# A graph network's softmax pass: another order of ScalarE's stages, and VectorE's one-hots in four separate pieces

**Profile.** One profiled execution on the slowest core, in us unless ns is written; L12 is line 12 of the kernel. 1 busy time (PEld: TensorE's weight loads), 2 busy tenths in 40 slices (PEclk: granted clock), 3 DMA queues, 4 the chain that ended last, 5 costly groups with the idle time before them and its releaser, 6 DMA issues. The chain is left out here.

```text
span 6635.7 us, 90455 instructions
## 1 busy us (share of the span) xinstructions
PE 3195.3 (48%) x16373; PEld 2619.2 (39%) x16374; DVE 3341.2 (50%) x9947; ACT 1177.2 (18%) x4996; POOL 4421.3 (67%) x4899
## 2 busy tenths in 40 slices
PE   5666666764444444124444448544444484444441
PEld 4555555534444444113333335333333343333331
DVE  4666666656666666753333337433333343333334
ACT  1111111234444444200000004100000020000000
POOL 3777777547766667257777774677777617777773
PEclk9877778656666666555555558655555585555555
DMA  2111111112222222112112223212221142221221
GB/s 57 51 51 51 51 51 52 33 32 56 52 50 49 49 50 51 26 43 52 52 52 52 53 52 121 80 52 53 52 53 52 51 163 53 52 53 52 53 52 42
DMA packets 217041, 365.22 MB, mean 55 GB/s; under 512 B 102129, under 2 KB 133892, under 8 KB 216836
## 3 DMA queue, kind: packets, MB, share of 16 engines
q0 software_dynamic: 140800, 292.24, 17.4%
q1 hardware_dynamic: 72332, 69.45, 3.0%
q10 hardware_dynamic: 3704, 1.63, 0.1%
HBM read 301.82 MB, written 61.20 MB: 55 GB/s over the span
## 5 line engine op out<-in xcount | busy, mean ns | idle before, releaser
L880 PE MATMUL bank<-ring,member 128*128 128x128 f32 x5280 | 1362.3, 440 | 2162.4 <-DVE member L716 893.3
L707 POOL DMA_INDIRECT ring<-rel_table,row_numbers x1760 | 1668.4, 948 | 696.3 <-issue 453.1
L836 DVE TENSOR_TENSOR acc<-acc,bank 128x128 f32 x3520 | 1005.0, 286 | 2181.1 <-PE bank L880 1805.0
L880 PEld LDWEIGHTS bank<-ring,member 128*128 128x128 f32 x5280 | 1175.5, 328 | 2348.9 <-issue 1492.3
L970 POOL DMA_INDIRECT ring<-soft_table,row_numbers x880 | 853.9, 970 | 389.0 <-issue 266.6
L707 POOL DMA_INDIRECT ring<-in_x,row_numbers x880 | 858.2, 975 | 272.8 <-issue 254.3
L707 POOL DMA_INDIRECT ring<-gin_table,row_numbers x880 | 835.9, 950 | 273.4 <-issue 230.8
L1098 PE MATMUL bank<-ring,member 128*128 128x132 f32 x1760 | 427.6, 418 | 613.9 <-ACT member L1036 477.7
L1098 PEld LDWEIGHTS bank<-ring,member 128*128 128x128 f32 x1760 | 376.4, 311 | 633.4 <-issue 534.3
L716 DVE TENSOR_TENSOR member<-col,node 128x512 f32<-128x512 f32 x660 | 458.7, 695 | 43.6 <-issue 43.4
L687 ACT COPY row_numbers<-rel_row 128x4 int32 (+1 forms) x440 | 84.5, 193 | 2096.8 <-DMA ring<-rel_table,row_numbers 2085.7
(11 more groups left out here) (258 smaller groups left out, 4402.0 us busy)
## 6 DMA issues: line engine op xcount, KB each, us to landing
ring<-rel_table,row_numbers POOLq DMA_INDIRECT x1760
rel_table<-gin_nodes_rows SPq DMA_DIRECT2D x49, 512.0 KB, 2.6
rel_table<-rel_nodes_rows SPq DMA_DIRECT2D x49, 512.0 KB, 2.6
ring<-in_x,row_numbers POOLq DMA_INDIRECT x880
ring<-soft_table,row_numbers POOLq DMA_INDIRECT x880
ring<-gin_table,row_numbers POOLq DMA_INDIRECT x880
soft_table<-attn_nodes_rows SPq DMA_DIRECT2D x49, 68.0 KB, 1.6
ring<-soft_table SPq DMA_DIRECT2D x49, 64.0 KB, 2.0
```

Of the source, the lines that this page charges most:

```text
L707: pool.indirect_dma_start(out=K.ring[:, u.s * UNIT + k, 0:width], out_offset=None, in_=table, in_offset=bass.IndirectOffsetOnAxis(ap=K.row ...
L836: nc.vector.tensor_tensor(into, into, banks[u.s % 2][:, k * P:(k + 1) * P], ALU.add).then_inc(added, 1)
L880: last = nc.tensor.matmul(banks[u.s % 2][:, k * P:(k + 1) * P], K.member[:, u.s, k, :], K.ring[:, u.s * UNIT + k, 0:D], start=True, stop=True)
```

**Old kernel.**

| | before |
|---|---|
| time, median of 3 | 6654.48 us |
| profiled execution | 6637.46 us, span 6635.7 us |
| first and last gather of the softmax pass start at | 1434.6 and 2654.3 us |
| busy in the whole span: GpSimd, VectorE, TensorE, ScalarE | 4421.3, 3341.2, 3195.3, 1177.2 us |
| busy from 1800 to 2000 us: GpSimd, VectorE, TensorE, ScalarE | 135.00, 127.90, 93.01, 92.68 us |

**Reference program.**

```python
h = (x @ W).reshape(n, HEADS, C)
a_s = jnp.einsum('nhc,hc->nh', h, att_src)
a_d = jnp.einsum('nhc,hc->nh', h, att_dst)
e = jax.nn.leaky_relu(a_s[src] + a_d[dst], NEG_SLOPE)
m = jax.ops.segment_max(e, dst, num_segments=n)
p = jnp.exp(e - m[dst])
z = jax.ops.segment_sum(p, dst, num_segments=n)
alpha = p / (z[dst] + EPS_SOFTMAX)
msg = h[src] * alpha[:, :, None]
out = jax.ops.segment_sum(msg, dst, num_segments=n)
```

**Patch.** ScalarE's stages get other lags and another order: the staging of row numbers stays at lag 0 while all the others go one chunk back; the four widenings move from between the copies to behind the exponent; the 16 copies that keep the maxima are split in four groups of four between and behind them. VectorE's four one-hot pieces, made in a row at the end of a step, become four stages spread over the step.

```diff
--- before.py
+++ after.py
@@ -1013,13 +1013,15 @@
                                           node_own[:, bass.ds(registers[0][k], 1), :, :].rearrange("p a j h -> p (a j h)"))
                 last.then_inc(own_ready, 1)
 
-            def keep_peaks(u):
-
-                after(act, max_ready, u, per=3, upto=1)
-                for k in range(CHUNK):
-                    after(act, peak_kept, u, per=CHUNK, upto=k)
-                    nc.scalar.copy(K.peak[:, bass.ds(registers[0][k], 1), :].rearrange("p a h -> p (a h)"),
-                                   node_u[:, u.s % 2, k, TOPMOST, :]).then_inc(peak_kept, 1)
+            def keep_peaks(j):
+
+                def stage(u):
+                    after(act, max_ready, u, per=3, upto=1)
+                    for k in range(j * UNIT, (j + 1) * UNIT):
+                        after(act, peak_kept, u, per=CHUNK, upto=k)
+                        nc.scalar.copy(K.peak[:, bass.ds(registers[0][k], 1), :].rearrange("p a h -> p (a h)"),
+                                       node_u[:, u.s % 2, k, TOPMOST, :]).then_inc(peak_kept, 1)
+                return stage
 
             def copy_turned(j):
                 def stage(u):
@@ -1042,9 +1044,10 @@
                 nc.scalar.activation(power[:, u.s % 2, :], over[:, :], ACT.Exp).then_inc(exp_ready, 1)
 
             pipeline(act, N, R, 3, stages(
-                N, (0, rows), (3, widen(0)), (2, copy_scores), (3, widen(1)), (2, copy_starts), (3, widen(2)),
-                (2, copy_turned(0)), (3, widen(3)), (2, copy_turned(1)), (2, copy_own), (2, copy_turned(2)),
-                (2, copy_turned(3)), (1, inputs), (2, exponent), (2, keep_peaks)))
+                N, (0, rows), (3, copy_scores), (3, copy_starts), (3, copy_turned(0)), (3, copy_turned(1)), (3, copy_own),
+                (3, copy_turned(2)), (3, copy_turned(3)), (2, inputs), (3, exponent), (3, widen(0)), (3, widen(1)),
+                (3, keep_peaks(0)), (3, keep_peaks(1)), (3, widen(2)), (3, widen(3)), (3, keep_peaks(2)),
+                (3, keep_peaks(3))))
 
         @block.tensor
         def _(pe):
@@ -1225,13 +1228,14 @@
                         nc.vector.tensor_tensor(into, into, sum_of(j, k), ALU.add).then_inc(added, 1)
                 return stage
 
-            def members(u):
-                after(dve, widened, u, 2, per=PER_CHUNK)
-                for j in range(PER_CHUNK):
+            def members(j):
+                def stage(u):
+                    after(dve, widened, u, 2, per=PER_CHUNK, upto=j + 1)
                     nc.vector.tensor_tensor(
                         member_b[:, u.s % 2, j * UNIT:(j + 1) * UNIT, :], bcast(K.col[:, :], 1, UNIT),
                         K.node[:, bass.ds(u.at(CHUNK, j * UNIT), UNIT)].unsqueeze(2).broadcast_to([P, UNIT, P]),
                         ALU.is_equal).then_inc(member_ready, 1)
+                return stage
 
             nc.vector.memset(crest[:, 1, :, :], -FAR)
             nc.vector.memset(K.acc[:, :, :], 0.0)
@@ -1244,9 +1248,10 @@
 
 
             pipeline(dve, N, R, 3, stages(
-                N, (3, messages(0)), (3, messages(1)), (2, run_maxima), (3, rescale), (3, add(0)), (2, run_ends),
-                (3, messages(2)), (3, add(1)), (3, messages(3)), (2, peaks), (2, summits), (2, node_values),
-                (3, add(2)), (2, edges), (2, overs), (3, add(3)), (1, members)))
+                N, (3, messages(0)), (3, messages(1)), (2, run_maxima), (1, members(0)), (3, rescale), (3, add(0)),
+                (2, run_ends), (3, messages(2)), (3, add(1)), (3, messages(3)), (1, members(1)), (2, peaks),
+                (2, summits), (2, node_values), (3, add(2)), (1, members(2)), (2, edges), (2, overs), (3, add(3)),
+                (1, members(3))))
 
 
 ATTENTION, SOFTMAX, GIN, RELATIONS, LAST = range(5)
```

**Predicted.** The prediction took each softmax chunk's chain of VectorE, TensorE and ScalarE as the bound, not GpSimd. A level ScalarE half and +0.9 to +1.3 us in VectorE's were summed to about +0.9 us x 55 = +50 us: 6702 us, range 6605 to 6755.

**After the run.** The edit hardly moved the run time (+0.46%).

The changed kernel takes 6686.35 us (median of 6 runs, 6679.77 to 6691.55) against 6654.69 us before (6 runs, 6651.03 to 6664.23): a ratio of 1.0046, 95% interval 1.0033 to 1.0059, or 31.7 us more. The profiled execution took 6691.55 us, its span is 6689.8 us.

What follows compares the result with a forecast made beforehand.

Steps and rivals of the forecast that it cites:

- GpSimd is not the bound: Softmax pass: staging indices earlier only turns GpSimd's wait for them (87.2 us in 32 waits) into one for a ring slot.
- The half where VectorE sets the pace: Softmax chunk, running maximum to next exponent: VectorE busy nearly throughout, three one-hot pieces added, +0.9 to +1.3 us.
- the first piece: One-hot piece between running maximum and exponent: hides in the 1.1 us of register loads before the rescale.
- a little of the second: Second one-hot piece between running maximum and exponent: a little of it fills a wait for TensorE.
- the third paid in full: Third one-hot piece between running maximum and exponent: its whole length adds to the chunk; three pieces are 1.9 us.
- The half where ScalarE sets the pace: Softmax chunk, exponent to next running maximum: VectorE idles 4.3 us, the change is about level, -0.4 to +0.3 us.
- three more widenings ahead of the score copy: ScalarE after the exponent: four widenings of about 0.6 us each where one stood, some +1.7 us.
- the sums that no longer stand before the score transposes: TensorE's first sums, 2.12 us, now run during the kept maxima instead of ahead of the score transposes.
- the 16 kept maxima: ScalarE's copies between exponent and score copy: all 16 are still ahead of the score copy.
- the 8.94 us: TensorE before the change: its first sums started 8.94 us late, for a widened one-hot.
- The sum: Both halves of a softmax chunk together: about +0.9 us x 55 = +50 us.
- The rival: Earlier sums pull the first half forward, more than paying for one-hots: 1.3 us a chunk, -70 us, 6585 us; faster 0.24.

**Why the prediction was right.**

**What sets the time.** Main cause: three quarters of VectorE's one-hot work were moved out of a stretch in which VectorE idles into the stretch in which VectorE sets the pace. With the spread pieces alone the kernel took 54.0 us more than before; with ScalarE's order alone 28.9 us less; with both, 31.7 us more. The forecast was 6702 us, the measured time 6686.35, on the forecast side and for the forecast reason; one term was mis-sized (below). The forecast cut a chunk's period in two: from the start of the running maximum (VectorE) to the exponent (ScalarE), in which VectorE is busy nearly throughout, and from the exponent to the next running maximum, in which ScalarE sets the pace and VectorE idles.

**GpSimd is not the bound.** The prediction said that staging the indices earlier would only turn GpSimd's wait for them into a wait for a free slot of the ring that the rows are gathered into. It did: over the pass the first fell from 122.4 to 26.2 us and the second rose from nothing listed to 72.3 us. With the whole change but late staging, the stretch from the first gather to the next pass's was 1487.4 us, with early staging 1487.3. The copy of the scores, which reads the gathered rows, had to wait for them in only 4 of 55 chunks before and in 2 after. The Trainium skill, Perfetto Trace Analysis, section Identifying the Most-Contended Engine, would have the engine with the highest occupancy optimized first; in the stretch of 800 us that is GpSimd (542.47 us busy before, against 516.90 of VectorE), and here the measurement decides otherwise: starting its gathers earlier shortened nothing. What repeats is a chain of three engines through each chunk of 22.65 us, and each of them idles in part of it.

**The half where VectorE sets the pace (running maximum to exponent).** Forecast: +0.9 to +1.3 us a chunk, with the first piece hidden in the register loads, a little of the second in a wait for TensorE, and the third paid in full. Measured: +1.12 us, from 13.22 to 14.34, made of 0.20 for the first, 0.69 - 0.35 = 0.34 for the second, and 0.59 for the third. With ScalarE's new order and only the first piece left there, the kernel took 11.0 us more than with none, 0.2 us a chunk. The first piece is nearly hidden because the register load goes on while VectorE computes: it takes 1.10 us with or without the piece and only starts 0.22 us later. The order within one engine's list matters so much because an engine doesn't overtake: in the chunk that was read TensorE had the picked edges ready at 2021.14 us, yet VectorE took its one-hot at 2021.41 and their reduction at 2022.02. By the Trainium skill (PSUM — Partial Sum Buffer, section Engine vs sequencer instructions) the queues of ScalarE, VectorE and GpSimd are strictly first in, first out; the timeline agrees, with that reduction 0.59 us later on the mean of 45 chunks behind the piece in front of it.

**The half where ScalarE sets the pace (exponent to running maximum): the term that was mis-sized.** Forecast: about level, -0.4 to +0.3 us. Measured: -0.60 us with the whole change, -0.53 with ScalarE's new list alone. The two terms were +1.7 us for three more widenings ahead of the score copy, and -2.1 us for the sums that no longer stand before the score transposes. The second came as -1.83. The first was too large: the score copy came only 1.06 us later. Three more widenings cost 1.55 us and not 1.7, as one begins before the other ends (two take 1.03 us from start to start, at 0.61 us each). And the 16 kept maxima, put down as unchanged, took 5.15 instead of 5.50 us; a pause of 0.40 us among them, in the chunk that was read before, is gone in the one read after. Why they are shorter wasn't tested. The last 0.13 us lie between the start of the exponent and the next instruction.

One reading in the forecast was off. It took the 8.94 us that TensorE idled ahead of its first sums as lateness for a widened one-hot. Those sums also read the rows that VectorE scales, and in that chunk of before the first scaling started at 2015.96 us, 2.49 us ahead of the sums:

```profile
2015.96 1.32 DVE L1202 TENSOR_TENSOR ring<-ring,soft_power 128x528 f32<-128x528 f32 x2
```

So the widening can have held them up by less than 2.5 us. After the change it is these scaled rows that release the first sums, at 2003.64 us in the chunk that was read. The forecast gain didn't rest on the 8.94 us but on the 2.12 us that the sums took ahead of the score transposes.

**The sum.** Forecast +0.9 x 55 = +50 us a pass. The middles of its own two ranges, +1.1 and -0.05, add up to 1.05 us a chunk, 58 us; no reason was given for 0.9. Measured +0.52 x 54 = +28 us a pass by the timeline, +26.2 us between the gathers, +31.7 us in the medians. The half which VectorE paces came out at the middle of its range, so the miss lies in the half which ScalarE paces: -0.60 us, where -0.4 was the best that was granted.

**The rival.** The forecast's strongest way to a faster kernel was that sums which start earlier pull ScalarE's half forward by more than the one-hots cost. That sums which start earlier pull it forward was true, and more than was granted; it didn't pay for the one-hots. It would have had to bring 1.3 us net beyond their price of 1.1, and that half became shorter by 0.6 in all.

**What to carry to other kernels.**

When a chain through several engines repeats, split its period by which engine sets the pace in each part, and move work only from an engine's busy part to its idle part. Cutting work into smaller stages and spreading them evenly does the opposite if the idle time sits in one place: here VectorE idled 4.3 us in one spot a chunk, and with all four one-hots moved back there the running maximum to exponent took 13.22 us again, as before. A change with two halves should be timed by halves: the one for ScalarE is worth 0.4% alone, and hid behind the loss of the other.

**What the runs showed of the hardware.**

- A VectorE instruction of 0.65 us in front of a rescale that needs 16 block numbers in registers cost 0.20 us: the gap ahead of the rescale shrank from 1.1 us (38.2 us in 35) to 0.7 (24.0 in 34), as the load of 1.10 us ran on the sequencer while VectorE computed and only started 0.22 us later.
- Two ScalarE widenings in a row overlap a little: 0.61 us each, they show as 1.12 us. The kept maxima don't, as each waits for the one before: 0.19 us each, eight of them take 2.37 us.
- Eight times in 34 chunks, once per round of the loop of four chunks, ScalarE stood for up to 2.7 us ahead of staging the indices, in no wait that the profile shows. Each time the compare-and-branch that closes the loop comes first, and nothing is recorded on ScalarE or its sequencer for 2.3 to 2.6 us behind it. It sits in the half that ScalarE paces, before and after alike (21.1 and 20.5 us in 800); the cause wasn't tested.

```profile
ACT row_numbers L982 <- issue: 20.5, 8, 2.7
```
